# First attention: who makes the second head's little high part, and who evicts one half of q

**Profile.** One profiled execution on the slowest core, in us unless ns is written; L12 is line 12 of the kernel. 1 busy time (PEld: TensorE's weight loads), 2 busy tenths in 40 slices (PEclk: granted clock), 3 DMA queues, 4 the chain that ended last, 5 costly groups with the idle time before them and its releaser, 6 DMA issues.

```text
span 419.5 us, 10413 instructions; the slowest of 8 cores (410.8 to 419.7 us)
## 1 busy us (share of the span) xinstructions
PE 330.8 (79%) x3825; PEld 268.2 (64%) x3825; DVE 295.6 (70%) x775; ACT 291.1 (69%) x428; POOL 232.6 (55%) x202
## 2 busy tenths in 40 slices
PE   2767889888888989898769972376699999878693
PEld 1544667666666767677569961254477777778583
DVE  1477798988798888989836667845668888554632
ACT  2369799898999999999832145237858888843532
POOL 3008489797978998999960122004647777940000
PEclk9989699999999999999969885567778888878699
DMA  5524599999999999999999110264459998890000
GB/s 154 93 63 98 129 189 207 198 188 222 177 211 205 199 195 227 241 227 232 192 214 218 48 52 0 68 208 59 93 127 134 178 157 164 142 164 0 2 0 13
DMA packets 215409, 59.62 MB, mean 142 GB/s; under 512 B 204736, under 2 KB 213824, under 8 KB 215360
## 3 DMA queue, kind: packets, MB, share of 16 engines
q1 hardware_dynamic: 215360, 58.96, 75.3%
HBM read 8.49 MB, written 0.13 MB: 21 GB/s over the span
## 4 chain that ended last, share of the span: by engine, by line
PE 49%; DVE 16%; ACT 15%; issue 7%; DMA 6%; POOL 5%; SPq 0%; DVEq 0%; POOLq 0%; ACTq 0%
PE big L833 6%; PE small L672 4%; DMA pT_job<-hl_job 4%; ACT p_job L1032 4%; PE big L886 4%; POOL hl_job L630 4%; PE small L763 3%; PE small L673 3%; PE small L674 3%; PE av L840 3%; PE av L841 3%; PE av L842 3%; ACT hl_job L1030 2%; PE small L833 2%; PE big L678 2%
## 5 line engine op out<-in xcount | busy, mean ns | idle before, releaser
L630 POOL TENSOR_TENSOR hl_job<-p_job,hl_job 128x128 f16<-128x128 f32 (+7 forms) x128 | 160.2, 1290 | 31.7 <-DVE hl_job L1310 18.0
L1032 ACT ACTIVATE p_job<-p_job,neg_max 128x128 f32<-128x128 f32 (+7 forms) x128 | 92.1, 763 | 0.8 <-DVE neg_max L1165 0.8
L645 POOL TENSOR_TENSOR hl_two<-probs,hl_two 128x1024 f16<-128x1024 f32 (+1 forms) x32 | 52.7, 1651 | 39.0 <-ACT probs L1042 37.5
L1165 DVE CUSTOM_DVE_ANT_0 p_job<-big,mask 128x1024 f32<-128x1024 f32 (+3 forms) x64 | 64.7, 1019 | 8.8 <-PE big L833 6.8
L1030 ACT ACTIVATE hl_job<-p_job,neg_max 128x1024 f16<-128x1024 f32 (+3 forms) x64 | 62.9, 983 | 8.2 <-DVE neg_max L1165 5.5
L840 PE MATMUL av<-v_all,pT_job 128*128 128x65 f16 x576 | 60.8, 195 | 8.6 <-DMA pT_job<-hl_job 8.6
L840 PEld LDWEIGHTS av<-v_all,pT_job 128*128 128x128 f16 x576 | 53.3, 98 | 21.6 <-issue 19.3
L841 PE MATMUL av<-v_all,pT_job 128*128 128x64 f16 x576 | 60.5, 196 | 0.0
L842 PE MATMUL av<-v_all,pT_job 128*128 128x65 f16 x576 | 60.3, 194 | 0.0
L842 PEld LDWEIGHTS av<-v_all,pT_job 128*128 128x128 f16 x576 | 54.1, 100 | 0.0
L841 PEld LDWEIGHTS av<-v_all,pT_job 128*128 128x128 f16 x576 | 53.9, 98 | 0.1
(11 more groups left out here) (340 smaller groups left out, 897.5 us busy)
## 6 DMA issues: line engine op xcount, KB each, us to landing
h_nat<-in_L_ffn_h_w SPq DMA_DIRECT2D x2, 1024.0 KB, 9.3
pT_job<-hl_job SPq DMA_TRANSPOSE x64, 4.7
w_qk<-in_L_attn_Wqkv_w SPq DMA_DIRECT2D x2, 512.0 KB, 5.9
w_nat<-in_L_ffn_w_w SPq DMA_DIRECT2D x3, 256.0 KB, 3.0
x_tok<-in_x SPq DMA_DIRECT2D x2, 256.0 KB, 4.5
w_qk<-in_L_attn_wq SPq DMA_DIRECT2D x8, 64.0 KB, 3.1
w_qk<-in_L_attn_wk SPq DMA_DIRECT2D x8, 64.0 KB, 3.8
w_vo<-in_L_attn_wv SPq DMA_DIRECT2D x1, 512.0 KB, 7.2
```

The costliest lines, as they stand in the source:

```text
L630: nc.gpsimd.tensor_tensor(hl_of(n, e)[:, WIDTH + columns.start:WIDTH + columns.stop], p_of(n, e)[:, columns], hl_of(n, e)[:, columns], ALU ...
L645: nc.gpsimd.tensor_tensor(part_of(n, size, e, 1), probs_of(n, size, e), part_of(n, size, e, 0), ALU.subtract).then_inc(pl_done, 1)
L1032: nc.scalar.activation(place, place, ACT.Exp, scale=-1.0, bias=bias).then_inc(exp_done, 1)
L1165: nc.vector.tensor_tensor_reduce(out=p_of(n, e)[:, columns], in0=(big, small)[size][e][:, 0:keys], in1=mask[:, S - keys:S], scale=-SCALE, ...
```

**Timings so far.**

| | before |
|---|---|
| time, median of 3 runs | 422.26 us (420.24 to 426.54) |
| profiled execution | 421.85 us; span of the core shown 419.5 us |
| span of the eight cores | 410.8 to 419.7 us, granted TensorE clock 0.871 to 0.926 |
| busy over the span | PE 330.8, VectorE 295.6, ScalarE 291.1, GpSimd 232.6 us |
| low parts on GpSimd, line 630 | 160.2 us, 128 of them, 1290 ns each |
| exponentials on ScalarE, lines 1030 and 1032 | 62.9 and 92.1 us |
| little high parts on VectorE, line 1310 | 28.0 us, 64 of them, 479 ns each |

**Reference program.**

```python
def _L0_attn_ref(x, wq, wk, wv, wo):      # x: (2, 1024, 128)
    scale = HEAD_DIM ** (-0.5)
    def proj(w):
        return jnp.einsum('bsh,eh->bse', x, w).reshape(B, S, N_HEADS, HEAD_DIM).transpose(0, 2, 1, 3)
    q, k, v = (proj(wq), proj(wk), proj(wv))
    scores = jnp.einsum('bhqd,bhkd->bhqk', q, k) * scale
    scores = jnp.where(causal, scores, -jnp.inf)
    probs = jax.nn.softmax(scores, axis=-1)
    out = jnp.einsum('bhqk,bhkd->bhqd', probs, v)
    return jnp.einsum('bse,he->bsh', out, wo)

x = _layernorm(x + _L0_attn_ref(x, ...))   # then an int8 FFN, a second attention and a gated FFN
```

**Patch.** The little high part of the second head (e = 1) is no longer a reduction of VectorE but a cast of GpSimd, in GpSimd's own queue just ahead of the subtraction that reads it. The first head's stays on VectorE. And the second half of q of pairs 1 to 7 is no longer evicted by ScalarE: VectorE copies it out of the bank as the high part and then subtracts it, the second waiting for the first.

```diff
     for kind in "kq":
         for half in range(2):
-            yield "item", kind, (p, half), "AD", ring
+            yield "item", kind, (p, half), "D" if p and (kind, half) == ("q", 1) else "AD", ring
...
+        hi_pool = sem("hi_pool")
...
                             pool.wait_ge(exp_done, count_of(n, size, e))
-                            pool.wait_ge(hi_act if size == BIG else hi_dve, 2 * n + e + 1)
+                            if size == BIG:
+                                pool.wait_ge(hi_act, 2 * n + e + 1)
+                            elif e == 0:
+                                pool.wait_ge(hi_dve, n + 1)
+                            else:
+                                if n >= 3:
+                                    pool.wait_ge(turned_of(n, e), 16 * (n // 3))
+                                nc.gpsimd.tensor_copy(hl_of(n, e)[:, columns], p_of(n, e)[:, columns]).then_inc(hi_pool, 1)
+                                pool.wait_ge(hi_pool, n + 1)
                             nc.gpsimd.tensor_tensor(hl_of(n, e)[:, WIDTH + columns.start:WIDTH + columns.stop],
                                                     p_of(n, e)[:, columns], hl_of(n, e)[:, columns],
                                                     ALU.subtract).then_inc(lo_pool, 1)
...
                 elif kind in ("q", "k"):
                     p, half = w
                     r = slice(half * BANK, (half + 1) * BANK)
+                    if "A" not in who:
+                        link(nc.vector.tensor_copy(q_hi[p % 2][:, r], ps))
                     rest((q_lo if kind == "q" else k_lo)[p % 2][:, r], ps, (q_hi if kind == "q" else k_hi)[p % 2][:, r])
...
                 elif kind == "hi":
                     n = step[1]
                     columns = columns_of(n, LITTLE)
-                    for e in range(2):
+                    for e in range(1):
                         dve.wait_ge(exp_done, count_of(n, LITTLE, e))
```

**After the run.** The kernel now needs 0.75% more time.

The changed kernel takes 424.68 us (median of 20 runs, 419.75 to 431.51) against 420.78 us for the kernel before in as many runs: a ratio of 1.0075, 95% interval 1.0045 to 1.0106, about 3.2 us slower.

The account below looks back on a forecast made before the run. It took ScalarE as the fullest engine from 60 to 100 us and GpSimd as the limit from 140 us on. From 422.3 us, 1.2 for the q half and 1.8 for GpSimd gave 425.3; it predicted 425.0 us, 418 to 432.

Parts of the forecast that it names:

- the q half: Pairs up to 140 us: VectorE's 0.69 us copy before the last q_lo, less savings, +0.3 us each over four, 1.2 us.
- This crediting: Against the 0.69 us copy stand 0.48 us saved on VectorE that round and up to 0.6 us on ScalarE.
- ScalarE's relief: Seven pairs lose one q eviction of 0.60 us on ScalarE, which then waits for VectorE.
- VectorE's relief: Each of the 32 rounds loses one little high part on VectorE, 0.48 us on average.
- The link from GpSimd to VectorE: Pairs up to 140 us: GpSimd's copy before the second subtraction delays VectorE's next negation by about 0.5 us.
- GpSimd as the limit from 140 us on: From 140 to 212 us GpSimd, 5.4 us idle, gets 6 us more and becomes the limit; 1.8 us in the sum.
- The rival of the prediction: All rounds: saturated ScalarE and VectorE are the limit, about 0.8 us a pair comes off, 416 us; no separate chance given.

**Why the prediction was right in its sum, and where its steps missed.**

A round is timed here from VectorE's first big negation to that of the next round; rounds with q (or k) are those in which q (or k) of the next pair of heads is made. The copy alone means a kernel in which VectorE copies the second half of q and both little high parts stay on VectorE; the casts alone means one in which GpSimd makes the second head's little high part and ScalarE still evicts all of q.

**The main cause.** The loss is VectorE's copy of the second q half. With it alone the kernel was slower by 1.0% (interval 0.06 to 1.95), and in the fifth pair of heads its round with q took 6.77 us against 6.15 before; with the casts alone, timed once more, the time was 0.998 of before (0.9946 to 1.0014) and the fifth pair took 21.47 us against 21.59; with copy and casts together, on the same chip, the ratio was 1.0082 (1.0041 to 1.0123). The changed kernel's fifth pair takes 22.10 us, 0.51 us more than before. An estimate from it for the seven pairs with a copy is 3.6 us; 3.2 us were measured. The agreement is rough: the second to fourth pair grew by 0.42 to 0.64 us, and the first by 1.8 us, where a longer stretch at TensorE's lower clock comes in (last section).

**The size and the direction.** The forecast was 425.0 us from 422.3, slower by about 3 us and within 2%. It came to 424.68 us and a ratio of 1.0075. But the sum was put together from two terms, 1.2 us for the q half and 1.8 us for a full GpSimd, of which the first was too small and the second isn't there. That they add up to what was measured is luck.

**The q half: right place, too small.** The forecast had the copy at 0.69 us in front of the last q_lo on the chain; it took 0.68 us there. It then set against it 0.48 us for the little reduction that VectorE no longer makes in that round and up to 0.6 us for ScalarE, and came to 0.3 us a pair, counted over four pairs. This crediting is the step that failed. Neither saving lies on the chain that the copy lengthens. The chain goes from the last q_lo to TensorE's little scores and on to the next round's big ones, and the reduction stands behind the second big negation, off that chain: with four reductions of 0.48 us less on VectorE the changed kernel's fifth pair takes 22.10 us against 22.15 with the copy alone. With the copy alone a round with q grew by 0.62 us, and it did so in all seven pairs, not in four. What the copy replaced was an eviction that ScalarE made beside VectorE's first subtraction; with both halves of q copied by VectorE, the copy that stands where VectorE had waited for ScalarE cost 0.02 us.

**ScalarE's relief: turned into a wait.** Before, ScalarE evicted both halves and found the second negation ready almost at once; in the changed kernel it waits for VectorE in the same place. ScalarE's timeline of a round with q on core 0, before and then in the changed kernel:

```profile
89.14 1.30 ACT L947 ACTIVATE q_hi<-small 128x512 fp32r<-128x512 f32 x2
...
91.17 0.93 ACT L1032 ACTIVATE p_job<-p_job,neg_max 128x768 f32<-128x768 f32 x1
92.14 0.94 ACT L1030 ACTIVATE hl_job<-p_job,neg_max 128x768 f16<-128x768 f32 x1
```

```profile
89.96 0.60 ACT L956 ACTIVATE q_hi<-small 128x512 fp32r<-128x512 f32 x1
90.46 0.92 ACT L1039 ACTIVATE hl_job<-p_job,neg_max 128x768 f16<-128x768 f32 x1
91.28 0.92 ACT L1041 ACTIVATE p_job<-p_job,neg_max 128x768 f32<-128x768 f32 x1
93.59 0.94 ACT L1039 ACTIVATE hl_job<-p_job,neg_max 128x768 f16<-128x768 f32 x1 [1.38 <-DVE neg_max L1176]
```

ScalarE saves 0.60 us of work and stands idle for 1.38 us. The fullest engine of a stage (37.2 of 40 us) was not what set the pace of this round; it was in turn fed by VectorE.

**VectorE's relief: turned into a wait too.** With the casts alone VectorE makes 32 reductions less. Who waited for whom from 60 to 215 us on core 0 (total us, times, longest), before and then with the casts alone:

```profile
DVE p_job L1165 <- PE big L833: 6.4, 16, 0.9
...
DVE p_job L1165 <- POOL hl_job L630: 0.6, 1, 0.6
```

```profile
DVE p_job L1176 <- PE big L842: 12.3, 18, 1.9
...
DVE p_job L1176 <- POOL hl_job L639: 5.8, 8, 1.2
```

VectorE's waits for TensorE's big scores and for GpSimd grow by 11 us together, and the pair stays as long as it was. The Trainium skill, in "Perfetto Trace Analysis", section "Optimizing Scalar/DVE Operations", says that offloading from VectorE to ScalarE or GpSimd may make sense if VectorE is saturated, and that between VectorE and GpSimd it might not help, because they share a port. The runs agree that it did not help, but the cause that they show is another: no duration grew (GpSimd's subtractions take 1285 ns against 1290, the subtractions of q 691 ns in both kernels). What VectorE was relieved of lay off the chain.

**The link from GpSimd to VectorE: there, and harmless.** GpSimd's end of a little part releases a later negation of VectorE, and the forecast put about 0.5 us into that link. It measured 0.20 us, with the casts alone: the first negation of the 768-key round waits 0.73 us for GpSimd's little low parts where it had waited 0.35 us for TensorE. But behind that negation VectorE had 0.63 us idle before the first q_lo, now 0.44 us, so the round with q is shorter by what the round before it was longer:

```profile
87.81 0.96 DVE L1176 CUSTOM_DVE_ANT_0 p_job<-big,mask 128x768 f32<-128x768 f32 x1 [0.73 <-POOL hl_job L639]
...
89.22 1.39 DVE L1086 TENSOR_TENSOR q_lo<-small,q_hi 128x512 fp32r<-128x512 f32 x2 [0.44 <-PE small L683]
```

With the cast put ahead of the first head's subtraction this shift goes (rounds with k and q of 6.23 and 6.15 us instead of 6.39 and 5.97) and the pair stays at 21.49 us.

**GpSimd as the limit from 140 us on: wrong.** The forecast added 1.8 us there, because 5.4 us idle in 72 would not hold 6 us more. With the casts alone GpSimd's queue has hardly a gap from 130 to 157 us (start, us; idle time stands in brackets only where there is some):

```profile
135.54 0.31 POOL L637 CAST hl_job<-p_job 128x128 f16<-128x128 f32 x1
135.93 4.78 POOL L639 TENSOR_TENSOR hl_job<-p_job,hl_job 128x128 f16<-128x128 f32 x4
140.64 0.41 POOL L637 CAST hl_job<-p_job 128x256 f16<-128x256 f32 x1
141.13 4.78 POOL L639 TENSOR_TENSOR hl_job<-p_job,hl_job 128x256 f16<-128x256 f32 x4
...
151.14 0.61 POOL L637 CAST hl_job<-p_job 128x512 f16<-128x512 f32 x1
```

It is full, and yet the pair takes 21.47 us: the casts fitted into the waits just to their end. The forecast took "nearly full" for "over full". On core 0, from 60 to 215 us, GpSimd's waits for VectorE's high parts fell from 12.6 to 5.6 us with the casts alone, and those for ScalarE's exponentials from 5.3 to 1.9 us. By the program it may lag up to two rounds behind before VectorE has to wait for it. The Trainium skill, "GPSIMD Engine Reference", section "Engine selection", calls operations of one input on GpSimd roughly line-rate; the trace agrees, 610 ns for the 512-wide cast against 682 ns for VectorE's reduction of the same tile.

**The rival of the prediction** was that ScalarE and VectorE are the true limit and that what they are relieved of comes off nearly whole, 416 us. The casts alone come nearest to it and gained nothing that the interval can tell from zero (0.998); 0.02 us of difference between one and two copied halves of q, with 0.60 us less for ScalarE, speak against it too.

**What to carry to other kernels.**

Before an operation is moved to a less busy engine, find the wait around its new place: if the queue there is idle just ahead of it, it is free up to that idle time; if it lands between two links of the chain, it costs nearly its whole length (0.62 of 0.68 us here), however full or empty the engines are. Ask also what the operation ran beside at its old place: here it had been hidden behind a subtraction. A saving may be counted against it only when it lies on the same chain, and work behind a later wait doesn't. Where rounds repeat to a hundredth of a microsecond, compare rounds, at the same granted clock: here they gave the answer when the whole time still left an interval of two per cent.

**What the runs showed of the hardware.**

GpSimd's cast from f32 to f16 takes 290, 396, 504 and 610 ns for 128, 256, 384 and 512 columns, VectorE's reduction of the same tiles 280, 414, 548 and 682 ns. So from 256 columns on the cast on GpSimd is the shorter one, while GpSimd's subtraction of a 512-wide tile takes 1166 ns.

In the first pair the change costs more than its copy, in the round with 640 keys, and what sets the cores apart there is TensorE's granted clock. Its mean from 42 to 54 us, on two cores of the kernel before and one of the changed:

```profile
core 0: us, PE busy (x) PEld busy (x) DVE busy (x) ACT busy (x) POOL busy (x), PEclk, DMA share, GB/s
42.00:54.00 12.00, 10.41 (x116) 7.66 (x116) 10.03 (x26) 9.86 (x15) 7.59 (x7) 0.86 0.69 148
```

```profile
core 3: us, PE busy (x) PEld busy (x) DVE busy (x) ACT busy (x) POOL busy (x), PEclk, DMA share, GB/s
42.00:54.00 12.00, 10.55 (x93) 7.59 (x93) 9.02 (x23) 8.97 (x14) 6.48 (x7) 0.72 0.51 113
```

```profile
core 2: us, PE busy (x) PEld busy (x) DVE busy (x) ACT busy (x) POOL busy (x), PEclk, DMA share, GB/s
42.00:54.00 12.00, 10.94 (x95) 7.80 (x97) 9.12 (x23) 8.84 (x14) 6.46 (x8) 0.73 0.52 117
```

All three spend part of it at the lower of the clock's two levels, 1.2 GHz (0.50). In steps of 1 us the first core shows 0.50 from 43 to 46 us, ahead of its round with 640 keys, which starts at 46.96 us; the other two show it from 42 to 48 us, into their rounds, which start at 46.78 and 47.25 us. The rounds take 6.29, 7.59 and 7.44 us. Over all traces (casts alone in either order in GpSimd's queue; q copied by VectorE, one half or both, without casts; the changed kernel with both parts):

```
                              cores at 0.86 or more: round     cores at 0.80 or less: round
before                        6 of 8: 6.22 to 6.34 us          2 of 8: 7.59, 7.60 us
casts alone (three traces)    11 of 24: 6.59 to 6.66 us        13 of 24: 7.70 to 8.01 us
q copied, half or both        none                             16 of 16: 6.82 to 7.46 us
changed (two traces)          none                             16 of 16: 7.18 to 7.95 us
```

So the longer stretch at 1.2 GHz costs 1.0 to 1.4 us in this round, and at equal clock the changed kernel's round is about as long as that of the kernel before (7.18 to 7.95 us against 7.59 and 7.60). All 32 cores traced with a copied half of q have the longer stretch, and 15 of the 32 without. So this part of the loss goes with the copy of q too, on the cores that had been spared before; how a copy on VectorE brings it about was not tried. Two of the eight cores had it in the kernel before, which may be why the time of the slowest core grew by less (3.2 us) than the sum of the shortest rounds (5.2 us).
